# Graph attention, hypergraph and two aggregation layers on one core: VectorE reads an ended block's sums in PSUM, and part of the norm's small work moves to GpSimd

## The chip, the core and the metric

The kernel runs on one core of a Trainium2 chip. Five engines work side by side and meet through semaphores: TensorE (PE, matrix products into PSUM), VectorE (DVE), ScalarE (ACT), GpSimd (POOL, which also issues some DMAs) and SyncE (SP, which issues DMAs only). Each engine runs its own instructions strictly in order, so an instruction that waits holds up all that stand behind it on the same engine. The metric is the device time of one launch in microseconds (us); lower is better.

## What is computed

Four layers over 4096 nodes with 128 features; after each one a residual is added and every node is normalised (mean and variance over its 128 features). The change touches the first layer and the normalisation of the first three.

```python
# layer 0: two heads of 64 features, 4096 x 4096 weights per head
conv = einsum('nd,hdf->hnf', x, kernels)
scores = elu(a_self[:, :, None] + a_neigh[:, None, :])
mask = exp(adj * -1e10) * -1e10          # edge: 0, no edge: -1e10
p = softmax(scores + mask, axis=-1)
x = layernorm(x + concat_heads(p @ conv))
x = layernorm(x + (adj.T @ x) / adj.sum(axis=0)[:, None])                   # layer 1
x = layernorm(x + x @ w_self + (adj @ x) @ w_agg)                           # layer 2
x = layernorm(x + pair_norm(relu(x @ w3 + adj @ (x @ w3) + x @ w3_self)))   # layer 3
```

## The kernel before

The attention layer takes the first 491 us. The 4096 target nodes are cut into 4 blocks of 1024 (`BLOCKS`, `BW`); within a block, 32 *units* (`NT`) go over the source nodes, 128 at a time. There are 128 units, numbered here from 0 to 127, and blocks 0 to 3. `STOPS[g]` is the number of the first unit behind block g (32, 64, 96, 128). A unit handles both heads, h = 0 and 1, and does four things in a chain over four engines:

1. ScalarE (L647) makes exponentials of a head, 1024 columns, into PSUM (`e_half(h)`).
2. VectorE (L890, `raw`) takes a maximum and a minimum and puts 1024 columns into the ring `xring`, which holds `XB` = 6 units.
3. GpSimd (L380, `weights`) multiplies them by the adjacency mask. Where `cuts(n)` names a head, VectorE has already masked that head's first 512 columns (L883), ScalarE makes the head's exponentials in two halves, and GpSimd multiplies only the other 512. Head 0 is always cut; head 1 in every eighth unit (n % 8 == 7), 16 times in all. I call these the extra masks.
4. TensorE (L474, L482, `weigh`) accumulates the weighted features of both heads in PSUM banks 4 and 5, and the sums of the weights in bank 6.

When a block has ended, its results are finished while the next block's units run. The step numbers in one table line say how many units behind the stop each step comes, on the engine that does it, after (on TensorE: before) the work of that unit:

```python
SUMS_AT, BACK_AT, TAKE_AT, FINISH_AT, STATS_AT, NORMALISE_AT, LOW_AT = 2, 2, 4, 8, 11, 16, 22
```

ScalarE copies banks 4, 5, 6 to `oT` (`sums`, L659). TensorE transposes them one after another into bank 7 (`back`, L494, three units in a row). ScalarE copies each transpose from PSUM to SBUF (`take`: L668 the sums of the weights to `den`, L673 a head to `att`). VectorE takes the reciprocal (L933), multiplies (L937, 1024 columns, both inputs in SBUF) and adds the result to the nodes `xn` (L940, both inputs in SBUF), one step behind each of three units. Then comes the norm, `norm_step`, one step a unit: statistics (L905), their merging (L909), variance plus epsilon (L911) on VectorE; the power -0.5 on GpSimd (L371, `POWER_AT` = 12 units behind the stop); minus mean times that on VectorE (L915, the *shift*). ScalarE applies scale and shift (L687) and writes the fp16 high part (L694); VectorE writes the low part (L922). Behind the last block these steps run without units between them.

GpSimd also issues the DMAs that turn the adjacency matrix into fp8 (`cast`, L358) ahead of set units (`CAST_AT`); SyncE loads the masks from there, transposed, into a ring (L282).

The other layers use the same `norm_step`, for 4 tiles of nodes at a time, beside the long products of TensorE (L514, L567).

## Time and profile before

| what | us |
|---|---|
| median of 3 runs (899.70 to 901.37) | 900.51 |
| the profiled execution, whole | 901.05 |
| its span, first to last instruction | 899.2 |
| attention, to the start of L514 on TensorE | 491.3 |
| VectorE busy over the span | 553.6 |
| GpSimd busy over the span | 462.5 |
| TensorE busy over the span | 785.9 |

The profile gives each instruction a start and a duration. A timeline row reads: start, duration, engine, line, operation, output tile and input tiles, how many instructions are merged, and in brackets the engine's idle time ahead of it and what ended that. Instructions of one engine overlap a little at their ends, so the distance between two starts is what a step costs; the durations add up to slightly more. The share of busy time over the whole span mixes the attention layer with three layers that have other limits, so it has to be read by stage.

### The profile page before, as it was taken

How to read it: one execution, taken by the hardware profiler on the slowest of the kernel's cores; microseconds unless marked ns; L12 is line 12 of the kernel's file. 1: busy time of each engine (PE TensorE's matmuls, PEld its weight loads, DVE VectorE, ACT ScalarE, POOL GpSimd, SP SyncE). 2: the span in 40 equal slices, each digit the busy share in tenths (PEclk: the TensorE clock that was granted, in tenths of full speed). 3: DMA queues.
4: the chain of work that ended last, by engine and by line, in shares of the span. 5: the costliest groups of instructions: out<-in, count | busy, mean ns of one | idle time of the engine just before them, and what ended most of it. 6: DMA issues, size and time to landing. Idle time of an engine off the chain costs nothing.

```text
span 899.2 us, 12326 instructions
## 1 busy us (share of the span) xinstructions
PE 785.9 (87%) x4582; PEld 344.2 (38%) x4582; DVE 553.6 (62%) x925; ACT 456.5 (51%) x651; POOL 462.5 (51%) x312
## 2 busy tenths in 40 slices
PE   6688889969889698797899999999999999999950
PEld 6111112212112111121113888885555555555530
DVE  4799997999999999989996353323112120010137
ACT  2788887769788687886975222121131221101024
POOL 1899999889999899988996000000000000000003
PEclk9799999979999999999899999999999999999985
DMA  9757989969889393440000254548576474764302
GB/s 165 78 68 129 102 92 112 127 110 132 88 169 94 71 114 51 108 127 1 0 1 12 72 160 146 175 106 187 94 153 129 111 169 93 141 141 102 86 0 93
DMA packets 249987, 92.40 MB, mean 103 GB/s; under 512 B 199312, under 2 KB 244048, under 8 KB 249936
## 3 DMA queue, kind: packets, MB, share of 16 engines
q1 hardware_dynamic: 236848, 74.75, 35.7%
q0 software_dynamic: 12672, 16.78, 20.4%
q8 instruction: 31, 0.51, 0.2%
q10 hardware_dynamic: 416, 0.20, 0.1%
q14 instruction: 20, 0.16, 0.1%
HBM read 89.59 MB, written 18.91 MB: 121 GB/s over the span
## 4 chain that ended last, share of the span: by engine, by line
PE 50%; DVE 24%; issue 9%; ACT 7%; POOL 7%; DMA 2%; POOLq 0%; SPq 0%; DVEq 0%; ACTq 0%
PE ps L567 25%; DVE xring L890 15%; PE ps L514 13%; POOL xring L380 5%; ACT ps L647 5%; DVE ps L883 5%; PE ps L474 5%; PE ps L482 3%; DMA xn<-in_x 2%; PE ps L588 2%; PE ps L589 2%; DVE shift_n L915 1%; PE ps L577 1%; PE ps L494 1%; POOL xring L412 1%
## 5 line engine op out<-in xcount | busy, mean ns | idle before, releaser
L380 POOL TENSOR_TENSOR xring<-xring,mring 128x512 f32<-128x512 f32 (+1 forms) x256 | 406.8, 1617 | 22.3 <-DVE xring L890 20.5
L647 ACT ACTIVATE ps<-ea_row,e_bias,sc 128x512 f32<-128x512 f32 (+1 forms) x400 | 340.2, 890 | 78.9 <-DVE xring L890 78.7
L890 DVE SCALAR_TENSOR_TENSOR xring<-ea_row,floor_r,ps 128x1024 f32<-128x1024 f32 x256 | 317.9, 1278 | 7.2 <-DVE ps L883 0.9
L474 PE MATMUL ps<-xring,convx 128*64 128x512 f32 x1024 | 260.3, 631 | 70.9 <-POOL xring L380 64.5
L474 PEld LDWEIGHTS ps<-xring,convx 128*64 128x64 f32 x1024 | 64.4, 140 | 257.0 <-POOL xring L380 149.3
L371 POOL TENSOR_TENSOR rstd<-var,minus_half 128x4 f32<-128x4 f32 (+1 forms) x20 | 22.7, 1137 | 239.6 <-DVE var L911 239.6
L482 PE MATMUL ps<-xring,eb 128*32 128x512 f32 x1024 | 139.9, 619 | 0.0
L514 PE MATMUL ps<-parts_a,stream 128*128 128x257 f16 x1024 | 114.1, 274 | 0.0
L567 PE MATMUL ps<-stream,ea_row 128*128 128x512 fp8e4 x512 | 113.0, 379 | 0.0
L567 PE MATMUL ps<-stream,parts_a 128*128 128x512 fp8e4 x512 | 113.0, 379 | 0.0
L761 ACT ACTIVATE xring<-ps 128x512 f32<-128x512 f32 x16 | 9.6, 597 | 197.6 <-PE ps L567 197.6
L883 DVE SCALAR_TENSOR_TENSOR ps<-ps,mring 128x512 f32<-128x512 f32 x144 | 99.6, 692 | 12.9 <-ACT ps L647 12.6
L514 PEld LDWEIGHTS ps<-parts_a,stream 128*128 128x128 fp8e4 x1024 | 100.0, 98 | 14.1 <-issue 0.8
L687 ACT ACTIVATE xn<-xn,shift_n,rstd 128x128 f32<-128x128 f32 (+1 forms) x96 | 39.9, 483 | 69.5 <-DVE shift_n L915 69.5
L1010 DVE TENSOR_SCALAR convx<-ps 128x512 f32 (+1 forms) x8 | 5.5, 692 | 111.5 <-PE ps L589 111.5
L567 PEld LDWEIGHTS ps<-stream,parts_a 128*128 128x128 f16 x512 | 50.2, 98 | 57.0
L567 PEld LDWEIGHTS ps<-stream,ea_row 128*128 128x128 f16 x512 | 50.1, 98 | 57.1
L408 POOL TENSOR_TENSOR pn<-pn,minus_half 128x1 f32<-128x1 f32 x1 | 0.5, 549 | 134.6 <-DVE pn L1042 134.6
L482 PEld LDWEIGHTS ps<-xring,eb 128*32 128x32 f32 x1024 | 20.4, 109 | 110.0 <-issue 110.0
L922 DVE SCALAR_TENSOR_TENSOR parts_a<-xn,parts_a (+2 forms) x12 | 11.2, 930 | 77.0 <-ACT parts_a L694 77.0
L588 PE MATMUL ps<-xring 128*128 128x128 f32 x128 | 24.9, 276 | 1.5 <-ACT xring L764 1.5
L915 DVE SCALAR_TENSOR_TENSOR shift_n<-mv,rstd 128x4 f32<-128x4 f32 (+1 forms) x20 | 12.4, 619 | 22.1 <-POOL rstd L371 22.1
(103 smaller groups left out, 367.2 us busy)
## 6 DMA issues: line engine op xcount, KB each, us to landing
stream<-adj SPq DMA_DIRECT2D x7, 2048.0 KB, 9.1
adj<-in_adj POOLq DMA_DIRECT2D x10, 1024.0 KB, 17.3
adj<-in_adj POOLq DMA_DIRECT2D x10, 512.0 KB, 12.1
ea_row<-a_rows SPq DMA_DIRECT2D x6, 512.0 KB, 5.4
xn<-in_x SPq DMA_DIRECT2D x4, 512.0 KB, 9.1
out<-xn SPq DMA_DIRECT2D x8, 256.0 KB, 2.1
stream<-adj SPq DMA_DIRECT2D x1, 1536.0 KB, 6.4
adj<-in_adj POOLq DMA_DIRECT2D x4, 256.0 KB, 15.3
```

What stands on the lines that cost most here:

```text
L371: nc.gpsimd.tensor_tensor(rstd[:, own], var[:, own], minus_half[:, 0:1].broadcast_to([P, tiles]), ALU.pow).then_inc(chain, 1)
L380: nc.gpsimd.tensor_tensor(rest, rest, mask_of(n, cols), ALU.mult).then_inc(p_made, 1)
L474: last = nc.tensor.matmul(ps[c * F:(c + 1) * F, 4 + h, :], convx[:, u, h, :], xring[:, n % XB, r * GW:(r + 1) * GW], start=u == 0, stop=u ...
L482: last = nc.tensor.matmul(ps[r * 32:(r + 1) * 32, DEN, :], eb[:, r // ROUNDS, u:u + 1].broadcast_to([P, 32]), xring[:, n % XB, r * GW:(r + ...
L514: last = nc.tensor.matmul(ps[:, 4 * slot + e, 0:2 * D + 1], stream[:, slot, t, first:first + 2 * P - 1:2], parts_a[:, t, :], start=t == 0, ...
L567: last = nc.tensor.matmul(ps[:, slot, :], parts[:, t, half * D:(half + 1) * D], stream_j[:, slot, t // 2, :, t % 2], start=t == 0 and half ...
L588: nc.tensor.matmul(ps[:, 4 + slot, cols], xT[:, slot, cols], w[:, 0, :], start=True, stop=False)
L647: nc.scalar.activation(e_half(h)[:, c0:c1], ea_row[:, b % 2, h, c0:c1], ACT.Exp, bias=e_bias[:, h, u:u + 1], scale=sc[:, h, u:u + 1]).then ...
L687: last = nc.scalar.activation(node, node, ACT.Identity, scale=rstd[:, at + i:at + i + 1], bias=shift_n[:, at + i:at + i + 1])
L883: nc.vector.scalar_tensor_tensor(out=cut, in0=cut, scalar=FINITE, in1=mask_of(n, slice(0, GW)), op0=ALU.min, op1=ALU.mult).then_inc(cut_ma ...
L890: nc.vector.scalar_tensor_tensor(out=xring[:, n % XB, h * BW:(h + 1) * BW], in0=ea_row[:, b % 2, h, :], scalar=floor_r[:, h, u:u + 1], in1 ...
L915: last = nc.vector.scalar_tensor_tensor(out=shift_n[:, own], in0=mv[:, own, 0], scalar=-1.0, in1=rstd[:, own], op0=ALU.mult, op1=ALU.mult)
```

## The change

Four things are changed.

* ScalarE's `take` is gone, and the buffers `att` and `den` with it. VectorE's `finish` now reads the transposes in PSUM: a reciprocal (bank to `rden`), then per head a multiplication in place in PSUM and an addition of PSUM to `xn`, each over 512 columns. The three steps come 5, 7 and 10 units behind the stop, and TensorE's transposes 2, 4 and 7 behind it, since bank 7 must be free again before the next one.
* The shift is now a GpSimd multiplication right behind the power. VectorE adds a small instruction, minus the mean, ahead of the variance, and no longer waits for the power or makes the shift. This holds for every use of `norm_step`.
* The norm's steps start 13 units behind the stop in place of 11, the power is 15 in place of 12, ScalarE's part 18 in place of 16 and the low part 24 in place of 22.
* The extra masks: every fourth unit of block 0 (8 of them) and every sixteenth of the later blocks (2 in each), 14 in all in place of 16. Unit 127 no longer has one.

```diff
-    POWER_AT = 12
-    SUMS_AT, BACK_AT, TAKE_AT, FINISH_AT, STATS_AT, NORMALISE_AT, LOW_AT = 2, 2, 4, 8, 11, 16, 22
+    POWER_AT = 15
+    SUMS_AT, BACK_AT, TAKE_AT, STATS_AT, NORMALISE_AT, LOW_AT = 2, (2, 4, 7), (5, 7, 10), 13, 18, 24
...
-            return (0, 1) if n % EIGHTH == EIGHTH - 1 else (0,)
+            return (0, 1) if n % (4 if n < NT else 16) == 3 else (0,)
...
                 nc.gpsimd.tensor_tensor(rstd[:, own], var[:, own], minus_half[:, 0:1].broadcast_to([P, tiles]), ALU.pow
+                                        ).then_inc(chain, 1)
+                pool.wait_ge(chain, count + 1)
+                pool.sem_inc(passed, 1)
+                nc.gpsimd.tensor_tensor(shift_n[:, own], minus_mean[:, own], rstd[:, own], ALU.mult
                                         ).then_inc(chain, 1)
...
-                    if 0 <= n - STOPS[g] - TAKE_AT < BACKS:
-                        take(g, n - STOPS[g] - TAKE_AT, BACK)
...
-                if k:
+                if 0 < k < POWER:
                     dve.wait_ge(chain, base + k)
...
                 elif k == 2:
+                    nc.vector.tensor_scalar(minus_mean[:, own], mv[:, own, 0], -1.0, None, ALU.mult)
                     last = nc.vector.tensor_scalar(var[:, own], mv[:, own, 1], EPS, None, ALU.add)
-                elif k == POWER:
+                else:
                     return
-                else:
-                    last = nc.vector.scalar_tensor_tensor(out=shift_n[:, own], in0=mv[:, own, 0], scalar=-1.0,
-                                                          in1=rstd[:, own], op0=ALU.mult, op1=ALU.mult)
...
+            def finish(g, k, bank):
+
+                dve.wait_ge(back_made, BACKS * g + k + 1)
+                if k == 0:
+                    sums = ps[:, bank, :].rearrange("p (i h c x) -> p h c i x", i=GT, h=HEADS, c=ROUNDS)
+                    nc.vector.reciprocal(rden[:].rearrange("p h (c i) -> p h c i", c=ROUNDS), sums[:, :, :, :, 0]
+                                         ).then_inc(back_taken, 1)
+                    dve.wait_ge(back_taken, BACKS * g + 1)
+                    return
+                h = k - 1
+                sums = ps[:, bank, :].rearrange("p (i c f) -> p c i f", i=GT, c=ROUNDS)
+                nc.vector.tensor_tensor(sums, sums, rden[:, h, :].rearrange("p (c i) -> p c i", c=ROUNDS).unsqueeze(3)
+                                        .broadcast_to([P, ROUNDS, GT, F]), ALU.mult).then_inc(scaled, 1)
+                nodes = xn[:, g * BT:(g + 1) * BT, h * F:(h + 1) * F].rearrange("p (c i) f -> p c i f", c=ROUNDS)
+                dve.wait_ge(scaled, HEADS * g + k)
+                nc.vector.tensor_tensor(nodes, nodes, sums, ALU.add).then_inc(back_taken, 1)
```

VectorE behind the end of block 0, before: from the reciprocal behind unit 40 to the addition behind unit 42.

```order
L933 RECIPROCAL rden<-den 128x16
L883 SCALAR_TENSOR_TENSOR ps<-ps,mring 128x512
L890 SCALAR_TENSOR_TENSOR xring<-ea_row,floor_r,ps 128x1024 x2
L937 TENSOR_TENSOR att<-att,rden 128x1024
L883 SCALAR_TENSOR_TENSOR ps<-ps,mring 128x512
L890 SCALAR_TENSOR_TENSOR xring<-ea_row,floor_r,ps 128x1024 x2
L940 TENSOR_TENSOR xn<-xn,att 128x1024
```

VectorE at the same place in the changed kernel (its own line numbers: L868 and L875 are the former L883 and L890): the reciprocal stands behind unit 37, the two steps of head 0 behind unit 39, those of head 1 behind unit 42.

```order
L918 RECIPROCAL rden<-ps 128x16
L868 SCALAR_TENSOR_TENSOR ps<-ps,mring 128x512
L875 SCALAR_TENSOR_TENSOR xring<-ea_row,floor_r,ps 128x1024 x2
L868 SCALAR_TENSOR_TENSOR ps<-ps,mring 128x512
L875 SCALAR_TENSOR_TENSOR xring<-ea_row,floor_r,ps 128x1024 x2
L924 TENSOR_TENSOR ps<-ps,rden 128x2x4x64
L928 TENSOR_TENSOR xn<-xn,ps 128x8x64
...
L924 TENSOR_TENSOR ps<-ps,rden 128x2x4x64
L928 TENSOR_TENSOR xn<-xn,ps 128x8x64
```

The two instructions of 1024 columns with both inputs in SBUF have become four of 512 columns with one input in PSUM.

VectorE, the small steps of block 0's norm, before: the variance behind unit 45, the shift behind unit 47.

```order
L911 TENSOR_SCALAR var<-mv 128x8
L883 SCALAR_TENSOR_TENSOR ps<-ps,mring 128x512
L890 SCALAR_TENSOR_TENSOR xring<-ea_row,floor_r,ps 128x1024 x2
L883 SCALAR_TENSOR_TENSOR ps<-ps,mring 128x512
L890 SCALAR_TENSOR_TENSOR xring<-ea_row,floor_r,ps 128x1024
L883 SCALAR_TENSOR_TENSOR ps<-ps,mring 128x512
L890 SCALAR_TENSOR_TENSOR xring<-ea_row,floor_r,ps 128x1024
L915 SCALAR_TENSOR_TENSOR shift_n<-mv,rstd 128x8
```

The same in the changed kernel, behind unit 47, with the merging of the statistics ahead of them.

```order
L894 BN_AGGR mv<-st 128x2 x8
L868 SCALAR_TENSOR_TENSOR ps<-ps,mring 128x512
L875 SCALAR_TENSOR_TENSOR xring<-ea_row,floor_r,ps 128x1024 x2
L896 TENSOR_SCALAR minus_mean<-mv 128x8
L897 TENSOR_SCALAR var<-mv 128x8
L868 SCALAR_TENSOR_TENSOR ps<-ps,mring 128x512
L875 SCALAR_TENSOR_TENSOR xring<-ea_row,floor_r,ps 128x1024 x2
```

The shift has left VectorE, two small instructions with one input stand side by side, and unit 47 has lost its extra mask.

## Rows read from the trace of the kernel before

**Rows 1.** Windows: us, busy PE, PEld, DVE, ACT, POOL, then PEclk, DMA share, GB/s.

```profile
28.00:134.00 106.00, 85.82 (x453) 18.93 (x455) 101.56 (x101) 87.61 (x105) 104.73 (x73) 0.94 0.76 92
134.00:256.00 122.00, 104.75 (x558) 23.64 (x556) 114.75 (x123) 91.81 (x115) 113.65 (x76) 0.94 0.85 111
...
372.00:491.30 119.30, 104.39 (x556) 23.70 (x552) 110.11 (x123) 91.42 (x116) 106.50 (x67) 0.96 0.14 40
```

**Rows 2.** Groups by shape: shapes, count, busy us, mean ns, idle before.

```profile
L890 DVE SCALAR_TENSOR_TENSOR xring<-ea_row,floor_r,ps 128x1024 f32<-128x1024 f32 x256 | 317.9, 1278 | 7.2 <-DVE ps L883 0.9
L380 POOL TENSOR_TENSOR xring<-xring,mring 128x1024 f32<-128x1024 f32 x112 | 246.8, 2204 | 0.7
L380 POOL TENSOR_TENSOR xring<-xring,mring 128x512 f32<-128x512 f32 x144 | 166.6, 1161 | 21.6 <-DVE xring L890 20.5
L883 DVE SCALAR_TENSOR_TENSOR ps<-ps,mring 128x512 f32<-128x512 f32 x144 | 99.6, 692 | 12.9 <-ACT ps L647 12.6
L940 DVE TENSOR_TENSOR xn<-xn,att 128x1024 f32<-128x1024 f32 x4 | 5.1, 1266 | 0.0
L982 DVE TENSOR_TENSOR xring<-xring,ps 128x512 f32<-128x512 f32 x8 | 5.5, 686 | 28.0 <-ACT xring L738 28.0
```

**Rows 3.** VectorE's timeline: first instruction of units 32, 33, 64 and 96.

```profile
134.13 0.69 DVE L883 SCALAR_TENSOR_TENSOR ps<-ps,mring 128x512 f32<-128x512 f32 x1
137.25 0.69 DVE L883 SCALAR_TENSOR_TENSOR ps<-ps,mring 128x512 f32<-128x512 f32 x1
...
256.07 0.69 DVE L883 SCALAR_TENSOR_TENSOR ps<-ps,mring 128x512 f32<-128x512 f32 x1
...
372.58 0.69 DVE L883 SCALAR_TENSOR_TENSOR ps<-ps,mring 128x512 f32<-128x512 f32 x1
```

**Rows 4.** Chain of waits near the end of block 3: start, us, what.

```profile
473.72 1.54 POOL xring L380
...
476.95 1.43 POOL xring L380
```

**Rows 5.** VectorE's timeline: idle ahead of units 35, 38, 99 and 101.

```profile
147.09 0.70 DVE L883 SCALAR_TENSOR_TENSOR ps<-ps,mring 128x512 f32<-128x512 f32 x1 [3.52 <-ACT ps L647]
...
158.18 0.70 DVE L883 SCALAR_TENSOR_TENSOR ps<-ps,mring 128x512 f32<-128x512 f32 x1 [1.59 <-ACT ps L647]
...
382.55 0.70 DVE L883 SCALAR_TENSOR_TENSOR ps<-ps,mring 128x512 f32<-128x512 f32 x1 [0.53 <-ACT ps L647]
...
389.97 0.70 DVE L883 SCALAR_TENSOR_TENSOR ps<-ps,mring 128x512 f32<-128x512 f32 x1 [1.03 <-ACT ps L647]
```

**Rows 6.** Lines 937, 915, 911: ns min/median/max, first and last start; attention only for 915, 911.

```profile
L937 DVE TENSOR_TENSOR att<-att,rden x4: 1226/1308/3956, 171.9 to 499.1; 128x1024 f32<-128x1024 f32 x4
...
L915 DVE SCALAR_TENSOR_TENSOR shift_n<-mv,rstd x3: 1402/4087/4109, 198.6 to 431.6; 128x8 f32<-128x8 f32 x3
...
L911 DVE TENSOR_SCALAR var<-mv x3: 164/165/165, 191.5 to 424.6; 128x8 f32<-128x8 f32 x3
...
  POOL rstd L371: 4.9, 3
```

**Rows 7.** Two one-input instructions in the prologue, 2 and 64 columns: ns.

```profile
L857 DVE TENSOR_SCALAR guard<-top x1: 170/170/170, 24.8 to 24.8; 128x2 f32<-128x2 f32 x1
...
L862 DVE TENSOR_SCALAR stream<-stream x1: 195/195/195, 25.3 to 25.3; 128x64 f32<-128x64 f32 x1
```

**Rows 8.** Timeline at the end of attention.

```profile
485.20 1.28 DVE L890 SCALAR_TENSOR_TENSOR xring<-ea_row,floor_r,ps 128x1024 f32<-128x1024 f32 x1
...
488.46 1.94 PE L474 MATMUL ps<-xring,convx 128*64 128x512 f32 x8
...
491.33 1.95 PE L514 MATMUL ps<-parts_a,stream 128*128 128x257 f16 x16
```

**Rows 9.** Timeline, where layer 2 begins on TensorE and its last input arrives.

```profile
606.08 13.98 PE L567 MATMUL ps<-stream,ea_row 128*128 128x512 fp8e4 x64
...
615.96 0.69 DVE L922 SCALAR_TENSOR_TENSOR ea_row<-xn,ea_row  x1 [2.87 <-ACT ea_row L694]
```

More of the change, by code:

```diff
@@ L43, in build @@
     PIECES = HEADS * ROUNDS
-    EIGHTH = 8
     LT = 8
@@ L150, in build @@
         minus_half = sb("minus_half", [P, 1])
-        rden = sb("rden", [P, BT, HEADS])
+        minus_mean = sb("minus_mean", [P, 2 * LT])
+        rden = sb("rden", [P, HEADS, BT])
         deg = sb("deg", [P, 4, GT])
@@ L198, in build @@
         back_taken = sem("back_taken")
-        added = sem("added")
+        scaled = sem("scaled")
         att_chain = [sem(f"att_chain{g}") for g in range(NT // LT)]
@@ L236, in cuts @@
         def cuts(n):
-            return (0, 1) if n % EIGHTH == EIGHTH - 1 else (0,)
+            return (0, 1) if n % (4 if n < NT else 16) == 3 else (0,)
+        CUTS = [sum(len(cuts(k)) for k in range(n)) for n in range(UNITS)]
         def cuts_before(n):
-            return n + n // EIGHTH
+            return CUTS[n]
         def e_before(n, h=0):
@@ L502, in _ @@
                 for g in range(BLOCKS - 1):
-                    if 0 <= n - STOPS[g] - BACK_AT < BACKS:
-                        if g == 0 and n == STOPS[0] + BACK_AT:
+                    if n - STOPS[g] in BACK_AT:
+                        if g == 0 and n == STOPS[0] + BACK_AT[0]:
                             pe.wait_ge(eaT_ready, 1)
-                        back(g, n - STOPS[g] - BACK_AT, BACK)
+                        back(g, BACK_AT.index(n - STOPS[g]), BACK)
                 weigh(n)
@@ L729, in _ @@
             sums(BLOCKS - 1)
-            for k in range(BACKS):
-                take(BLOCKS - 1, k, (BACK, 4, 5)[k])
             finish(BLOCKS - 1)
@@ L958, in _ @@
                 for g in range(BLOCKS - 1):
-                    k = n - STOPS[g] - FINISH_AT
-                    if 0 <= k < 3:
-                        finish(g, k)
+                    if n - STOPS[g] in TAKE_AT:
+                        finish(g, TAKE_AT.index(n - STOPS[g]), BACK)
                     k = n - STOPS[g] - STATS_AT
@@ L966, in _ @@
                         finish_low(g)
-            for k in range(3):
-                finish(BLOCKS - 1, k)
+            for k in range(BACKS):
+                finish(BLOCKS - 1, k, (BACK, 4, 5)[k])
             for k in range(NORM):
```

29 lines of the change are left out of this document (1 added, 28 removed).

## The prediction

> **What bounds the kernel now.** I read the busy time by stretch first, block by block [rows 1], since the whole-span shares mix attention with layers that run on TensorE alone. In block 0 (28 to 134 us) GpSimd is busy for 104.7 of 106.0 us and VectorE for 101.6: GpSimd sets the pace, VectorE hardly less. In block 1 (134 to 256) VectorE has 114.8 and GpSimd 113.7 of 122.0, in block 3 VectorE 110.1 and GpSimd 106.5, with 5 us of tail in which VectorE has nothing left. TensorE has 104.4 of 119.3. So in attention two engines are near their limit, a little apart, and each time one of them stands still the time is hardly won back.
>
> Next the pace of a unit. VectorE begins unit 32 at 134.13 and unit 33 at 137.25: 3.12 us for a unit without an extra mask [rows 3]. GpSimd's fell due 3.23 us apart where nothing else was in the way [rows 4]. An extra mask costs VectorE one L883 of 0.69 us, 0.72 with the gap, and saves GpSimd 2.20 - 1.16 = 1.04 us [rows 2].
>
> Then what a block costs beyond its units. The starts of units 32, 64, 96 [rows 3] and the end of VectorE's last L890 at 485.20 + 1.28 = 486.48 [rows 8] give blocks of 121.9, 116.5 and 113.9 us. Their own 32 units are 32 x 3.12 + 4 x 0.72 = 102.7 us. So 19.2, 13.8 and 11.2 us are work and waits of the block that has ended. This is the share that the change works on, and two things in it stand out. VectorE waits for ScalarE's exponentials 3.52 and 1.59 us in block 1, and 0.53 and 1.03 us in block 3 [rows 5]; ScalarE itself is late there: its `sums` and `take` stand ahead of those exponentials in its order, and both wait for TensorE. And VectorE's instructions with two SBUF inputs are stretched: L915, on 8 columns, took 1.40, 4.09 and 4.11 us, while L911, on as many columns with one input, took 0.165; L937 took 3.96 us once and 1.31 at the median [rows 6].
>
> **The change part by part, in VectorE's time.**
>
> Extra masks: four more in block 0, +4 x 0.72 = +2.9 us; two fewer in each later block, -6 x 0.72 = -4.3. Sum -1.4. In block 0 VectorE is ahead of GpSimd, which in turn gets 4 x 1.04 = 4.2 us earlier to the end of block 0: the masks move work from the engine that is late to the one that is ahead.
>
> The finish of a block: out go L937 (3.96 + 1.31 + 1.31), three L940 of 1.27 and three small reciprocals; with the overlaps off, 5.3 us in block 1 and 2.6 in blocks 2 and 3, taking 0.25 for a reciprocal on both sides. In come two multiplications in PSUM and two additions from PSUM, of 512 columns each. The trace has no multiplication with a broadcast input in PSUM. The nearest rows are L883, which reads and writes PSUM beside one SBUF input, at 0.69 us, and L982, which adds PSUM to SBUF, at 0.69 us [rows 2]. Half of L940 (0.63) is the lower bound, and L940's full 1.27, if PSUM ran at half the pace, the upper. I take 0.69 since the shape is the same: 4 x 0.69 + 0.25 and a little for the waits between them, 3.1 us a block. Sum (3.1 - 5.3) + 2 x (3.1 - 2.6) = -1.2 us; with the upper bound it would be +5.8.
>
> The shift: out go 1.40 + 4.09 + 4.11 = 9.6 us in blocks 1 to 3 [rows 6], 9.4 without overlap; in comes one more instruction like L911, 0.1 us each after overlap. Sum -9.1 us. GpSimd takes the shift: its price is not in the trace. By L380's two shapes it is between 0.1 us (what is left of 1.16 us at no columns) and 1.2. I count 0.5 a block, on GpSimd alone. The variance now stands just ahead of its use by GpSimd, which stood idle for it 4.9 us in all [rows 6]; now GpSimd has unit 47's (79's, 111's) work to do meanwhile.
>
> ScalarE's waits: without `take`, ScalarE no longer waits for TensorE's transposes, so the 1.59 us of unit 38 and the 1.03 us of unit 101 go, and the like of it in block 2. The 3.52 us at unit 35 came from `sums`, which wait for the last products of block 0, and those were late because GpSimd was late; with GpSimd 4.2 us earlier and VectorE 2.9 later they have 7.1 us more, so I expect what an undisturbed `sums` costs, the 0.53 of unit 99. That is -3.0 - 1.6 in block 1 and -1.0 in each of blocks 2 and 3: -6.6 us. The waits are not gone from the program: VectorE now waits itself for a transpose, three units after TensorE is to make it; ScalarE had two. I count nothing for it, because TensorE lags by less than three units where GpSimd keeps up.
>
> The end: unit 127 loses its extra mask, so behind VectorE's last result GpSimd has 2.20 us to do in place of 1.16, with TensorE waiting: +1.0.
>
> Behind attention (408 us) I count nothing. VectorE and ScalarE do the norms beside TensorE's long products. The nearest place is the start of layer 2: its first product starts at 606.08, takes 13.98 us and needs the last eighth of its inputs at 606.08 + 7/8 x 13.98 = 618.3; they are there at 615.96 + 0.69 = 616.65 [rows 9]. The slack of 1.7 us covers a longer norm chain (0.1 us for the added instruction, at most 1.1 for GpSimd in place of VectorE).
>
> Sum: -1.4 - 1.2 - 9.1 - 6.6 + 1.0 = -17.3 us. The profiled execution took 901.05 us (span 899.2), which is 0.5 above the median of the runs. 901.05 - 17.3 - 0.5 = **883.2 us**.
>
> Does GpSimd allow that? It stood idle 21.6 us ahead of L380 [rows 2] and 4.9 ahead of the power [rows 6]. It gets two more masks' worth of work (2.1 us) and three shifts (1.5). If it never stood idle again, it would end 26.5 - 3.6 = 22.9 us sooner. So it permits 17.3, but not much more: 901.05 - 22.9 - 0.5 = 877.7 us is about the floor.
>
> **The rivals.**
>
> *The stall only changes its instruction.* The change replaces one instruction that could be held up by GpSimd by a pair of one-input instructions that now run while GpSimd is busy. Whether those can be held up the trace does not show: each time L911 ran in attention, GpSimd was idle and waiting for it [rows 6]. For it speaks that such an instruction reads two columns at a time: 62 columns more cost 195 - 170 = 25 ns [rows 7], 0.4 ns each, where L890 against L883 pays 586 ns for 512, 1.1 ns each [rows 2]. The Trainium skill, "VectorE: DVE Perf Modes", section "What auto-detection actually checks", says that a one-source operation with both sides in SBUF and even counts uses both read ports; and "SBUF — State Buffer", section "Who interferes with whom", that such an instruction and one with two SBUF inputs both need the port pair that GpSimd uses, while one with a single SBUF input in the plain mode does not. By that rule the four PSUM instructions are safe and the pair is not. Against the rival: L937 and L940, which stood directly behind a unit's second L890 as the pair will, took 1.3 us in five cases of six, so an instruction at that place mostly slips in between two of GpSimd's. Price: one wait per block like the mean of the three L915, 9.6 / 3 - 0.16 = 3.0 us, so +9.1: 892.3 us. If the wait were no longer than L915's shortest, +3.7: 886.9.
>
> *Slower than before: both instructions of the pair wait, and each as long as the longest L915.* That is six waits of 4.11 - 0.16 = 3.95 us, +23.7: 906.9 us. It decides from (902.3 - 883.2) / 6 = 3.2 us a wait on. Against it: after the first has its turn, the second is directly behind it, and of the six long two-input instructions just named only one was held up for over 2 us [rows 6].
>
> *VectorE waits for the transposes.* The ring lets VectorE be six units ahead of TensorE; at the take of unit 37 it may be as far ahead as TensorE having finished unit 31, while the transpose stands behind unit 33. Two units, 6.4 us, less the 3.1 of unit 37 itself, at worst 3.3 a take, and 9.9 if all of a block's takes met it. With 5 us in each block: +15, 898 us. For it speaks the lag behind block 0, where ScalarE's waits were largest [rows 5]; against it that GpSimd gets 4.2 us earlier there, and in blocks 2 and 3 ScalarE's wait of about 1 us at a distance of two units fits easily into three.
>
> *GpSimd's idle time closes completely*: the floor above, 878 us. For it speaks that VectorE's remaining waits are small ones that follow from ScalarE's, which may vanish with `take`.
>
> **How the numbers follow.** Forecast, 880 to 887 with the middle at 883: 0.60. The floor side, 876 to 880: 0.14. The stall moves (887 to 895): 0.15. Transposes late (around 898): 0.05. Slower, 903 to 907: 0.04. The rest, 0.02, lies within 0.2% of no change. A measurement of this kernel can tell 0.2% (1.8 us) from no change. The multiplication's upper bound (+7) ends at 890 and is in the range. From 876 to 893 the range holds the forecast, the floor and most of the moved stall. Faster by over 0.2%: 0.94; within 0.2%: 0.02; slower: 0.04.
>
> **What would show it.** In the profile of the changed kernel: the two new kinds of 512-column instructions at 0.69 us with a small spread; no wait of VectorE for ScalarE over 1 us behind a block's end; blocks 1 to 3 each about 110 us long, from 122, 117 and 114; GpSimd idle for VectorE clearly under 20 us; attention ending near 474 us, and the rest of the program still 408 us. Wrong would be: minus-mean and variance at 1 to 4 us (the first rival); VectorE idle with a TensorE transpose as releaser; a new wait of TensorE in layer 2 for the norm's low part, which would say that the slack of 1.7 us did not cover GpSimd's shift.

## The result, and the profile of the changed kernel

The changed kernel takes **888.26 us** (median of 4 runs, 887.64 to 888.46) against 900.48 us before (899.7 to 901.37). The ratio is 0.9863, with a 95% interval of 0.9846 to 0.988. So it is 12.2 us faster. The forecast was 17.3 us and 883.2 us; the measured time is 5.1 us above it, inside the range of 876 to 893 but above the forecast's own band of 880 to 887. The profiled execution has a span of 886.3 us, 12.9 less than before.

Busy time by stretch (length, then PE, PEld, DVE, ACT, POOL with their counts, granted TensorE clock, DMA share, GB/s). The cuts are the starts of units 64 and 96 on VectorE and the end of attention.

```profile
28.00:134.00 106.00, 88.06 (x467) 19.33 (x467) 101.90 (x103) 87.13 (x107) 103.69 (x75) 0.94 0.76 94
134.00:249.00 115.00, 100.35 (x540) 22.73 (x540) 112.70 (x125) 90.38 (x112) 109.52 (x74) 0.97 0.89 121
249.00:361.00 112.00, 99.24 (x520) 22.60 (x516) 109.74 (x123) 89.90 (x112) 106.68 (x72) 0.94 0.64 93
361.00:478.60 117.60, 104.50 (x567) 23.76 (x566) 109.42 (x123) 89.72 (x111) 106.55 (x68) 0.97 0.17 41
478.60:886.30 407.70, 373.61 (x2390) 240.13 (x2388) 101.19 (x402) 85.23 (x186) 28.72 (x38) 0.96 0.52 120
```

Against [rows 1]: attention ends at 478.5 in place of 491.3. What comes behind takes 407.7 us, as before (899.2 - 491.3 = 407.9). The whole gain is therefore in attention, and so is the shortfall.

VectorE's timeline of the changed kernel (start us, length us, engine, line, operation, tiles, shape, count): the starts of units 32, 64, 96 and 127. Behind them stands TensorE's first product of the next layer, which ends attention.

```profile
136.61 0.69 DVE L868 SCALAR_TENSOR_TENSOR ps<-ps,mring 128x512 f32<-128x512 f32 x1
...
249.66 0.69 DVE L868 SCALAR_TENSOR_TENSOR ps<-ps,mring 128x512 f32<-128x512 f32 x1
...
361.15 0.69 DVE L868 SCALAR_TENSOR_TENSOR ps<-ps,mring 128x512 f32<-128x512 f32 x1
...
469.47 0.69 DVE L868 SCALAR_TENSOR_TENSOR ps<-ps,mring 128x512 f32<-128x512 f32 x1
```

```profile
478.49 1.95 PE L519 MATMUL ps<-parts_a,stream 128*128 128x257 f16 x16
```

Unit 32 starts 2.5 us later than in [rows 3], since block 0 has four more masks on VectorE. Unit 64 starts 6.4 us earlier, unit 96 11.4 us, unit 127 13.1 us (469.47 against 482.55).

The groups of the changed kernel by shape within attention (28 to 479 us) that answer to [rows 2] and [rows 6]: line, engine, operation, tiles, shapes, count, busy us, mean ns, idle before with its releaser. Line 868 is VectorE's mask (883 before), 875 its instruction on the exponentials (890), 385 GpSimd's mask (380), 905 the low part (922).

```profile
L868 DVE SCALAR_TENSOR_TENSOR ps<-ps,mring 128x512 f32<-128x512 f32 x142 | 98.3, 692 | 4.7 <-ACT ps L652 4.6
L905 DVE SCALAR_TENSOR_TENSOR parts_a<-xn,parts_a 128x1024 f16<-128x1024 f32 x3 | 13.4, 4451 | 0.0
...
L924 DVE TENSOR_TENSOR ps<-ps,rden 128x512 f32<-128x512 f32 x6 | 4.2, 693 | 0.0
L928 DVE TENSOR_TENSOR xn<-xn,ps 128x512 f32<-128x512 f32 x6 | 4.1, 686 | 0.2
...
L896 DVE TENSOR_SCALAR minus_mean<-mv 128x8 f32<-128x8 f32 x3 | 0.7, 226 | 0.0
L897 DVE TENSOR_SCALAR var<-mv 128x8 f32<-128x8 f32 x3 | 0.5, 158 | 0.0
```

```profile
L385 POOL TENSOR_TENSOR xring<-xring,mring 128x512 f32<-128x512 f32 x142 | 164.3, 1163 | 19.9 <-DVE xring L875 19.5
...
L376 POOL TENSOR_TENSOR shift_n<-minus_mean,rstd 128x8 f32<-128x8 f32 x3 | 0.6, 204 | 0.5 <-POOL rstd L372 0.5
```

The four PSUM instructions have the price that the prediction gave them (693 and 686 ns for 0.69 us). The minus-mean and the variance are short (226 and 158 ns). VectorE's idle time for ScalarE fell from 12.6 to 4.6 us. One row stands out: the low part, which the prediction does not name. Here is the same line in both kernels, for blocks 1 to 3 (ns min/median/max, first and last start us); the kernel before comes first, the changed one second.

```profile
L922 DVE SCALAR_TENSOR_TENSOR parts_a<-xn,parts_a x3: 1454/1459/1461, 225.2 to 455.5; 128x1024 f16<-128x1024 f32 x3
```

```profile
L905 DVE SCALAR_TENSOR_TENSOR parts_a<-xn,parts_a x3: 3908/3950/5494, 222.4 to 447.0; 128x1024 f16<-128x1024 f32 x3
```

The same instruction on the same data went from 4.4 us in three calls to 13.4 us: **+9.0 us**. It reads two tensors in SBUF. What stood beside it on GpSimd shows in the timelines of both engines. First the kernel before, in block 1:

```profile
225.18 1.46 DVE L922 SCALAR_TENSOR_TENSOR parts_a<-xn,parts_a 128x1024 f16<-128x1024 f32 x1
...
224.38 1.17 POOL L380 TENSOR_TENSOR xring<-xring,mring 128x512 f32<-128x512 f32 x1
...
225.50 3.12 POOL L380 TENSOR_TENSOR xring<-xring,mring 128x1024 f32<-128x1024 f32 x1
```

Then the changed kernel, in block 2:

```profile
335.47 3.95 DVE L905 SCALAR_TENSOR_TENSOR parts_a<-xn,parts_a 128x1024 f16<-128x1024 f32 x1
...
335.07 1.17 POOL L385 TENSOR_TENSOR xring<-xring,mring 128x512 f32<-128x512 f32 x1
...
336.19 2.15 POOL L385 TENSOR_TENSOR xring<-xring,mring 128x1024 f32<-128x1024 f32 x1
```

In both, VectorE's instruction comes while GpSimd works on the half piece of a unit. Before, that piece ends 0.37 us after VectorE's start (224.38 + 1.17 - 225.18). VectorE then has its turn, and it is GpSimd's next instruction that is long: 3.12 us against a mean of 2.20 [rows 2]. In the changed kernel the piece ends 0.77 us after VectorE's start, GpSimd goes straight on with the 1024 columns, and VectorE has its turn only behind those. In these rows it is GpSimd's place relative to VectorE, some 0.4 us of it, that differs.

Call **lag** the time from the end of VectorE's last instruction on a unit to the end of GpSimd's last on the same unit. Where GpSimd waits for each unit it is 2.28 us, its smallest value (1.30 for a unit with an extra mask). Just ahead of the low part it was 2.28 to 2.29 us before (units 53, 85, 117) and 2.64 to 2.68 now (units 55, 87, 119). It is larger now because GpSimd does the power and the shift, 1.66 + 0.20 us, without having stood idle ahead of them, and because a unit without an extra mask adds 0.1 us to the lag where one with it takes 1.6 off. The new places of the masks leave none between unit 51 and the low part.

### The profile page after: what moved, and what is told of

Its sections match the earlier page's. It is cut to its first block, busy times and chain, and to the rows that moved or that the text cites. A ratio compares the mean times of both kernels' runs of the same rounds, so it can differ in the third digit from the quotient of the medians.

```text
span 886.3 us, 12323 instructions
## 1 busy us (share of the span) xinstructions
PE 784.9 (89%) x4582; PEld 343.9 (39%) x4582; DVE 548.0 (62%) x931; ACT 450.2 (51%) x637; POOL 459.6 (52%) x332
## 3 DMA queue, kind: packets, MB, share of 16 engines
q0 software_dynamic: 12672, 16.78, 20.6%
## 4 chain that ended last, share of the span: by engine, by line
PE 45%; DVE 31%; ACT 10%; issue 8%; POOL 3%; DMA 2%; POOLq 0%; DVEq 0%; SPq 0%; ACTq 0%
PE ps L572 25%; DVE xring L875 20%; PE ps L519 13%; ACT ps L652 7%; DVE ps L868 7%; POOL xring L385 2%; DMA xn<-in_x 2%; PE ps L593 2%; PE ps L594 2%; PE ps L479 1%; ACT xn L676 1%; PE ps L487 1%; PE ps L582 1%; POOL xring L417 1%; ACT mring L771 1%
## 5 line engine op out<-in xcount | busy, mean ns | idle before, releaser
L385 POOL TENSOR_TENSOR xring<-xring,mring 128x512 f32<-128x512 f32 (+1 forms) x256 | 400.3, 1597 | 20.6 <-DVE xring L875 19.5
L875 DVE SCALAR_TENSOR_TENSOR xring<-ea_row,floor_r,ps 128x1024 f32<-128x1024 f32 x256 | 317.8, 1279 | 6.1 <-DVE ps L868 0.5
L868 DVE SCALAR_TENSOR_TENSOR ps<-ps,mring 128x512 f32<-128x512 f32 x142 | 98.3, 692 | 4.7 <-ACT ps L652 4.6
L905 DVE SCALAR_TENSOR_TENSOR parts_a<-xn,parts_a (+2 forms) x12 | 20.1, 1679 | 90.4 <-ACT parts_a L683 90.4
L905 DVE SCALAR_TENSOR_TENSOR ea_row<-xn,ea_row (+1 forms) x8 | 5.5, 692 | 35.1 <-ACT ea_row L683 35.1
## 6 DMA issues: line engine op xcount, KB each, us to landing
adj<-in_adj POOLq DMA_DIRECT2D x10, 1024.0 KB, 17.3
```

What stands on the lines that cost most here:

```text
L385: nc.gpsimd.tensor_tensor(rest, rest, mask_of(n, cols), ALU.mult).then_inc(p_made, 1)
L868: nc.vector.scalar_tensor_tensor(out=cut, in0=cut, scalar=FINITE, in1=mask_of(n, slice(0, GW)), op0=ALU.min, op1=ALU.mult).then_inc(cut_ma ...
L875: nc.vector.scalar_tensor_tensor(out=xring[:, n % XB, h * BW:(h + 1) * BW], in0=ea_row[:, b % 2, h, :], scalar=floor_r[:, h, u:u + 1], in1 ...
L905: nc.vector.scalar_tensor_tensor(out=parts[:, bass.ds(t0, tiles), D:2 * D], in0=xn[:, bass.ds(t0, tiles), :], scalar=HL, in1=parts[:, bass ...
```

## The experiments

Theory A was formed from these rows: the low part is long because of the lag at which it meets GpSimd, and the shift and the masks matter to it only through the lag. Theory B: it is long because of its new place in the program, or because the shift is on GpSimd at all. Beside these runs the kernel before took 900.77 us (beside the runs of the changed kernel with late masks, with old masks, with two probes and with the low part out of PSUM), 901.17 (beside those with one part alone and the one with a probe at the low part) and 900.82 (beside the shift with the low part out of PSUM, its control, and one late mask). In four versions, the ones named with the low part out of PSUM or with a probe at its place, that part of blocks 0 to 2 is computed from whatever stands in a PSUM bank: they leave out the true low part, their results are off, and they serve only to read times.

**The masks of the later blocks moved ahead of the low part.** Same instructions on every engine, other places.

```diff
-            return (0, 1) if n % (4 if n < NT else 16) == 3 else (0,)
+            return (0, 1) if (n % 4 == 3 if n < NT else n % NT in (19, 24)) else (0,)
```

> The changed kernel with the two extra masks of blocks 1 to 3 behind other units: 19 and 24 units into the block in place of 3 and 19. Same number of instructions on every engine. Theory A (lag): the low part took 5.49, 3.95 and 3.91 us in the changed kernel in place of 1.46 because it comes at a point where GpSimd is 2.7 to 3.0 us behind VectorE's end of a unit; where it was quick, before, GpSimd was 2.28 us behind, its smallest distance. An extra mask just ahead of the low part takes 1.7 us off that distance, so GpSimd is at its smallest distance again: low parts of 1.3 to 1.6 us each, and 8 to 9 us less in all, 879 to 881 us. Theory B: the low part is long because of its place (behind another unit) or because GpSimd now does the shift: low parts stay at 3.9 to 5.5 us and the time at 888 us.

Measured: **878.91 us** (878.25 to 879.44, 5 runs), ratio 0.9756 with an interval of 0.9742 to 0.9769. The low part and GpSimd in this run:

```profile
L905 DVE SCALAR_TENSOR_TENSOR parts_a<-xn,parts_a x3: 1221/1222/1272, 223.2 to 440.8; 128x1024 f16<-128x1024 f32 x3
```

```profile
332.06 1.22 DVE L905 SCALAR_TENSOR_TENSOR parts_a<-xn,parts_a 128x1024 f16<-128x1024 f32 x1
...
332.28 2.01 POOL L385 TENSOR_TENSOR xring<-xring,mring 128x512 f32<-128x512 f32 x1 [0.16 <-DVE xring L875]
```

The bracket at GpSimd's instruction says that it had caught up and waited 0.16 us for VectorE. The low parts take 3.7 us together in place of 13.4, so 9.6 less, and the kernel is 9.3 us faster than the changed one. The shift is still on GpSimd and the low part as late in the block as in the change: theory B falls. This version computes the same as the change and is faster than both kernels.

**The low part reads PSUM.** The second input comes from a bank of PSUM that does not hold the high part, so the true low part is left out.

```diff
-                low_part(att_high, g + 1, parts_a, g * LT, LT, parts1_ready)
+                dve.wait_ge(att_high, g + 1)
+                for k in range(2):
...
+                        in1=ps[:, BACK, :].rearrange("p (t d) -> p t d", t=GT), op0=ALU.mult, op1=ALU.subtract)
```

> The changed kernel, but the low part of the ended block (blocks 0 to 2) reads its second input from a PSUM bank in place of SBUF, in two instructions of 512 columns; its values are therefore not the low part (the last block's is untouched). Nothing else moves. If it is the two SBUF inputs that let GpSimd hold the instruction up (theories A and B), each of the two takes 0.69 us, 1.4 us a block, and the time falls by 7 to 9 us, to 879 to 881 us. If it is something else at that place (a wait for ScalarE's high part, a queue), the time stays at 888 us and the two instructions are long or stand behind a wait.

Measured: **878.18 us** (877.82 to 878.31, 5 runs). Both instructions of a block, in block 2:

```profile
330.68 1.28 DVE L944 SCALAR_TENSOR_TENSOR parts_a<-xn,ps 128x512 f16<-128x512 f32 x2
```

With one input in PSUM nothing is held up, at the same place and with the same lag (2.66 to 2.70 us just ahead of it). All six take 0.68 us, and 10.1 us are gained. So the loss needs two SBUF inputs and GpSimd's lag together. It was not a wait for ScalarE's high part, since this version waits for that too.

**The old places of the masks in the changed kernel.**

```diff
-            return (0, 1) if n % (4 if n < NT else 16) == 3 else (0,)
+            return (0, 1) if n % 8 == 7 else (0,)
```

> The changed kernel with the extra masks where they were before the change (units 7, 15, 23, 31 of every block). By the terms of the recorded sum the undo costs +1.4 us of VectorE's masks, up to 3 us of waits behind block 0 (GpSimd late again) and gives back 1.0 at the end: 888 + 0.5 to 888 + 3.5, if the low part stays at 3.9 to 5.5 us (theory B). Theory A (lag): the masks of units 15 and 23 of the block stand ahead of the low part (24 units in) and bring GpSimd to its smallest distance, so low parts of 1.3 to 1.6 us, which gives back 8 to 9 us: 880 to 883 us.

Measured: **887.31 us** (886.04 to 887.42, 4 runs). The low parts:

```profile
L905 DVE SCALAR_TENSOR_TENSOR parts_a<-xn,parts_a x3: 1285/1292/4142, 223.5 to 447.8; 128x1024 f16<-128x1024 f32 x3
```

Theory A was right in two blocks of three. In block 1 two DMA issues (1.57 us together) stand on GpSimd just ahead of the low part and put it back again, and the low part took 4.14 us; that these issues are the cause was not tested. The three give back 6.6 us, but the time fell by only 1.0: above the 880 to 883 that theory A had given, since one block missed and the old places cost more than counted, and below theory B's 888.5 to 891.5. VectorE's idle time for ScalarE rose from 4.6 to 7.4 us, the 3.5 us wait behind block 0 is back, and two more masks cost 1.4 us. Of the 5.6 us that the old places cost, 1.4 us stay unexplained. So in this kernel the new places of the masks are worth more than the prediction's -1.4 + 1.0 - 3.0, as long as they don't hold up the low part.

**Two small probes on VectorE in units where GpSimd lags by 4 us.**

```diff
+                    if n == STOPS[g] + (17, 18, 17)[g]:
+                        nc.vector.tensor_scalar(probe1[:], mv[:, own, 0], -1.0, None, ALU.mult)
+                    if n == STOPS[g] + (18, 17, 18)[g]:
+                        nc.vector.tensor_tensor(probe2[:], mv[:, own, 0], mv[:, own, 1], ALU.mult)
```

> The changed kernel with two added instructions of VectorE on 8 columns, both SBUF to SBUF, 17 and 18 units into blocks 1 to 3: one with one input (a product with a constant, the form of the minus-mean), one with two inputs (a product of two tensors); they change places from block to block. GpSimd is some 4 us behind there and busy throughout. First rival of the prediction: a one-input instruction in the mode that takes both read ports is held up like one with two: both kinds take 1 to 4 us. Other theory: only two SBUF inputs are held up: the one-input probe takes 0.16 to 0.23 us each time, the two-input probe 1 to 4 us. If neither is held up, 0.16 to 0.25 us both. The time itself rises by what the probes take, 1 to 12 us.

Measured: **882.48 us** (one run). It is 5.8 us *faster* than without the probes, against every theory on record. The probes of block 1, with one input (line 958) and with two (line 960), and the three of each kind:

```profile
199.14 1.16 DVE L958 TENSOR_SCALAR probe<-mv 128x8 f32<-128x8 f32 x1
...
203.32 0.18 DVE L960 TENSOR_TENSOR probe<-mv 128x8 f32<-128x8 f32 x1
```

```profile
L958 DVE TENSOR_SCALAR probe<-mv x3: 191/1139/1158, 199.1 to 419.6; 128x8 f32<-128x8 f32 x3
...
L960 DVE TENSOR_TENSOR probe<-mv x3: 176/195/1173, 203.3 to 423.8; 128x8 f32<-128x8 f32 x3
```

Whichever probe stands first, 17 units into the block, takes 1.14 to 1.17 us, and the one a unit later 0.18 to 0.20. The kind makes no difference: one input between SBUF and SBUF is held up like two. And each microsecond that VectorE loses there, GpSimd catches up: the lag at units 50, 82 and 114 is 3.29 to 3.32 us in place of 4.34 to 4.38, and just ahead of the low part it is 2.28 to 2.29 in place of 2.64 to 2.68. The low parts behind the probes took 1.62, 1.46 and 1.46 us, 8.8 less than in the changed kernel, for some 4.0 us of probes. **A held-up instruction of VectorE lets GpSimd catch up for the next one.**

**Only the shift.** The kernel before, with the minus-mean on VectorE and the shift on GpSimd.

```diff
-                    last = nc.vector.scalar_tensor_tensor(out=shift_n[:, own], in0=mv[:, own, 0], scalar=-1.0,
-                                                          in1=rstd[:, own], op0=ALU.mult, op1=ALU.mult)
...
+                nc.gpsimd.tensor_tensor(shift_n[:, own], minus_mean[:, own], rstd[:, own], ALU.mult
+                                        ).then_inc(chain, 1)
```

> The kernel before with one part of the change: the norm's shift on GpSimd (VectorE forms the minus-mean beside the variance), nothing else moved. The recorded sum gives this part -9.1 us: 891.4 us, with the low part as quick as before (1.46 us). Theory A (lag) says that VectorE's long shift was also what let GpSimd catch up ahead of the low part: without it GpSimd is further behind when the low part comes, so that the low part takes 3 to 5.5 us in most blocks and gives back 4 to 9 us of the 9.1: 892 to 900 us.

Measured: **904.66 us** (904.07 to 905.21, 4 runs), ratio 1.0044 with an interval of 1.0028 to 1.0061. The part that was to bring half of the gain makes the kernel slower when it is alone.

```profile
L925 DVE SCALAR_TENSOR_TENSOR parts_a<-xn,parts_a x3: 5018/6559/6857, 221.2 to 455.0; 128x1024 f16<-128x1024 f32 x3
```

```profile
221.24 6.86 DVE L925 SCALAR_TENSOR_TENSOR parts_a<-xn,parts_a 128x1024 f16<-128x1024 f32 x1
...
220.55 1.16 POOL L385 TENSOR_TENSOR xring<-xring,mring 128x512 f32<-128x512 f32 x1
...
221.68 2.13 POOL L385 TENSOR_TENSOR xring<-xring,mring 128x1024 f32<-128x1024 f32 x1
...
223.77 1.15 POOL L385 TENSOR_TENSOR xring<-xring,mring 128x512 f32<-128x512 f32 x1
...
224.89 2.12 POOL L385 TENSOR_TENSOR xring<-xring,mring 128x1024 f32<-128x1024 f32 x1
```

VectorE waits through four instructions of GpSimd, two whole units, and has its turn at 227.0. Without the long shift the lag at unit 48 is 5.9 us in place of 2.3. The three low parts take 18.4 us, 14.1 more than before, and the shift's 9.6 us are gone. Theory A was right in kind; its range ended at 900 because it took the low parts of the changed kernel as the longest possible.

**The same with the low part out of PSUM, and its control.** To the kernel with the shift on GpSimd, and to the kernel before as it is, this edit:

```diff
-                low_part(att_high, g + 1, parts_a, g * LT, LT, parts1_ready)
...
+                        in1=ps[:, BACK, :].rearrange("p (t d) -> p t d", t=GT), op0=ALU.mult, op1=ALU.subtract)
```

> The kernel before with the shift on GpSimd (as in the run that did this alone, 904.7 us) and the low part of blocks 0 to 2 reading a PSUM bank in place of the high part, in two instructions of 512 columns (its values are not the low part). The low parts took 6.86, 6.56 and 5.02 us in that run, 18.4 together; here 6 x 0.69 = 4.1. If the shift's recorded 9.1 us are real and were only given back by the low part, the time is 901.2 - 9.1 - 0.3 = 891.8 us (904.7 - 14.3 = 890.4 by the other way). Rival: something else is held up in its place (the copies' product, the high part), and the time stays above 896.

> The kernel before with only the low part of blocks 0 to 2 reading a PSUM bank in two instructions of 512 columns (its values are not the low part). There the low part is not held up (3 x 1.46 us), so both theories expect next to nothing: 4.1 - 4.4 = -0.3 us, 900.9 us. It is what the run with the shift on GpSimd and the same low part is to be compared with.

Measured: **892.45 us** (892.21 to 892.7, 4 runs) with the shift on GpSimd, and 900.16 us (899.04 to 901.02, 10 runs) for the control, whose interval against the kernel before, 0.9983 to 1.0002, holds no change. So the shift alone is worth 7.7 us where the low part can't be held up. What is missing from the 9.1 went to another instruction with two SBUF inputs, the product on ScalarE's copies, here in all four blocks:

```profile
L940 DVE TENSOR_TENSOR att<-att,rden x4: 1224/2627/4027, 172.2 to 490.7; 128x1024 f32<-128x1024 f32 x4
```

Its median is 2.6 us against 1.31 in [rows 6]: in block 2 it now took 4.03 us in place of 1.31, a loss of 2.7 us, of which smaller waits for ScalarE (11.2 us against 13.0 in the control) gave a part back. In the full change this product is gone.

**Only the finish out of PSUM.** `take` and its copies leave ScalarE; masks, shift and the places of the norm are as before.

```diff
-                    nc.vector.tensor_tensor(nodes, nodes, att[:], ALU.add).then_inc(added, 1)
...
+                nc.vector.tensor_tensor(nodes, nodes, sums, ALU.add).then_inc(back_taken, 1)
```

> The kernel before with one part of the change: VectorE takes the ended block's sums out of PSUM in two multiplications and two additions of 512 columns, ScalarE's copies are gone; masks, shift and the places of the norm's steps as before. By the recorded sum: -1.2 us for the finish, -3.6 for ScalarE's waits of about 1 us that the copies caused (the wait of 3.5 us for the sums behind block 0 stays, since GpSimd is as late as before): about 895.7 us. Theory A: VectorE's shift still stands ahead of the low part and is itself held up as before (1.4 to 4.1 us), the low part stays at 1.3 to 1.5 us; the same time. Rival: the waits only move to the transposes, and the time stays within 2 us of 900.5.

Measured: **892.94 us** (892.66 to 893.55, 4 runs), 8.2 us faster than before and 2.8 below what the recorded sum gave. VectorE up to 475 us:

```profile
L864 DVE SCALAR_TENSOR_TENSOR ps<-ps,mring 128x512 f32<-128x512 f32 x143 | 99.1, 693 | 7.9 <-ACT ps L648 7.6
L896 DVE SCALAR_TENSOR_TENSOR shift_n<-mv,rstd 128x8 f32<-128x8 f32 x3 | 9.6, 3193 | 0.0
...
L903 DVE SCALAR_TENSOR_TENSOR parts_a<-xn,parts_a 128x1024 f16<-128x1024 f32 x3 | 4.2, 1395 | 0.0
```

The idle time for ScalarE falls from 12.6 to 7.6 us, the shift still takes 9.6 us, and the low part stays quick. With the finish's own 2.0 us of busy time less, 7.0 of the 8.2 us are named. The finish is the part of the change that pays most by itself, and the lag just ahead of the low part stays at 2.28 us.

**Only the masks.**

```diff
-            return (0, 1) if n % EIGHTH == EIGHTH - 1 else (0,)
+            return (0, 1) if n % (4 if n < NT else 16) == 3 else (0,)
```

> The kernel before with one part of the change: the new places of VectorE's extra masks (eight in block 0, two in each later block). By the recorded sum: -1.4 us of masks, +1.0 at the end, -3.0 of the wait for the sums behind block 0: 897 us. Rival: GpSimd, with two more masks' work in each later block, gets further behind; VectorE's shift and the low part find it at another distance and change by 0 to 3 us each, to either side: 892 to 903 us, read from their durations.

Measured: **898.53 us** (897.66 to 900.53, 10 runs), ratio 0.9977 with an interval of 0.9967 to 0.9987: 2.6 us faster, 1.5 above the recorded sum and inside the range of the rival. All three kinds of instruction with two SBUF inputs changed their lengths in some block (shift, low part, product on the copies, the last over all four blocks):

```profile
L917 DVE SCALAR_TENSOR_TENSOR shift_n<-mv,rstd x3: 196/2127/6897, 194.1 to 427.6; 128x8 f32<-128x8 f32 x3
```

```profile
L924 DVE SCALAR_TENSOR_TENSOR parts_a<-xn,parts_a x3: 1459/1462/6459, 223.8 to 452.5; 128x1024 f16<-128x1024 f32 x3
```

```profile
L939 DVE TENSOR_TENSOR att<-att,rden x4: 1224/1658/5703, 170.6 to 495.8; 128x1024 f32<-128x1024 f32 x4
```

In attention the nine of them (three of a line) took 27.6 us against 20.6 before, and the fewer masks and waits gave more than that back. An edit that touches none of these instructions moves their length by up to 5 us: the low part of block 2 took 6.46 in place of 1.45 us, the shift 6.90 in place of 4.09 in block 1 and 0.20 in place of 4.11 in block 2. The lag ahead of the low parts was 2.29 us in blocks 1 and 3 and 5.20 in block 2.

The three parts alone give +3.5, -8.2 and -2.6 us, -7.3 in sum; together they give -12.2. The costs don't add: the traces show that each part changes the lag at which the others' instructions arrive. The fourth part, the later places of the norm's steps, has no run of its own, so its share of the difference is open.

**One input, at the very place of the low part.** The run with the low part out of PSUM, plus one product with a constant on 8 columns ahead of it.

```diff
+                nc.vector.tensor_scalar(probe1[:], ps[:, BACK, 0:LT] if g == 1 else mv[:, g % 2 * LT:g % 2 * LT + LT, 0],
+                                        -1.0, None, ALU.mult)
```

> The kernel of the run whose low part reads PSUM (its values are not the low part) with a product of 8 columns with a constant just ahead of it, at the very place where the changed kernel's low part was held up (24 units into blocks 1 to 3): input and output in SBUF in blocks 1 and 3, input in PSUM in block 2. If a one-input instruction between SBUF and SBUF is held up like one with two SBUF inputs, the probes of blocks 1 and 3 take about what the low part lost there, 3 to 4.5 us, and that of block 2 0.15 to 0.25 us; the time rises by 5 to 8 us over 878.2. If it only has to wait for the end of one GpSimd instruction, because it is short, blocks 1 and 3 show 0.3 to 1.5 us. If one input is never held up, all three take about 0.2 us.

Measured: **886.29 us** (one run), 8.1 us over the same without a probe.

```profile
222.09 4.46 DVE L942 TENSOR_SCALAR probe<-mv 128x8 f32<-128x8 f32 x1
...
335.47 0.16 DVE L942 TENSOR_SCALAR probe<-ps 128x8 f32<-128x8 f32 x1
...
444.39 2.87 DVE L942 TENSOR_SCALAR probe<-mv 128x8 f32<-128x8 f32 x1
```

An instruction with one input, 8 columns wide, is held up for 4.3 and 2.7 us where the low part was (5.49 and 3.91 us in all). With its input in PSUM it takes 0.16 us. This is the mechanism of the prediction's first rival, at another place. The Trainium skill, "VectorE: DVE Perf Modes", section "What auto-detection actually checks", and "SBUF — State Buffer", section "Who interferes with whom", say that a one-source instruction between SBUF and SBUF reads through both ports and so needs the pair that GpSimd uses. This run agrees, with 4.46 and 2.87 us against 0.16. It is one run.

**One late mask in place of two.**

```diff
-            return (0, 1) if (n % 4 == 3 if n < NT else n % NT in (19, 24)) else (0,)
+            return (0, 1) if (n % 4 == 3 if n < NT else n % NT == 24) else (0,)
```

> The changed kernel with one extra mask in each of blocks 1 to 3 in place of two, 24 units into the block, just ahead of the low part. VectorE does three masks less (-2.2 us against the run with masks at 19 and 24, 878.9 us), GpSimd 3.1 us more. Theory A (lag): without the mask at 19 GpSimd is about 4.3 us behind when it comes to the mask at 24, which leaves it 2.6 us or more behind, above its smallest distance of 2.28; so the low part is held up again in blocks 2 and 3, 3 to 4 us each, and the time is 882 to 886 us. Rival: one mask just ahead is enough, or the mask itself shields the low part: 876 to 878 us.

Measured: **882.37 us** (882.21 to 882.51, 4 runs), 3.5 us more than with two, inside the expectation of the lag. But only one low part was long, not two, and the variance of the pair was held up in its stead:

```profile
L905 DVE SCALAR_TENSOR_TENSOR parts_a<-xn,parts_a x3: 1219/1249/3476, 221.7 to 440.9; 128x1024 f16<-128x1024 f32 x3
```

```profile
300.54 2.17 DVE L897 TENSOR_SCALAR var<-mv 128x8 f32<-128x8 f32 x1
```

So the first rival can come true in a kernel that differs only in its masks: 2.17 us for the variance against 0.16, where the lag one unit ahead was 2.78 us in place of 2.55.

## Why the prediction came out as it did

The kernel is faster for the reasons named, and the time is in the range, but the working has one step that failed. The time fell not in the forecast's band (880 to 887) but in the one given to the first rival (887 to 895, a chance of 0.15). That it is 888 and not 892 is in part luck: VectorE's idle time fell 3.2 us more than counted and the finish gained 0.8 more, which covered up a good part of the 9.0 us lost. VectorE starts unit 127 13.1 us earlier. By the groups up to there:

| term, us | prediction | measured |
|---|---|---|
| shift off VectorE, minus-mean on it | -9.1 | -9.6 + 0.7 = -8.9 |
| VectorE idle (for ScalarE, TensorE, itself) | -6.6 | 11.5 - 21.3 = -9.8 |
| finish out of PSUM | -1.2 | 9.1 - 11.1 = -2.0 |
| extra masks (to unit 127) | -0.7 | -0.7 |
| low part | 0 (not named) | 13.4 - 4.4 = +9.0 |
| more instructions overlap by 0.08 each, rest | | -0.7 |
| sum to unit 127 | -17.6 | -13.1 |
| behind it: its mask -0.7, GpSimd's work | -0.7 + 1.0 | +0.2 |

- **The step that failed** is the one on the shift. It took L915's 9.1 us as gone with the instruction. They were VectorE's waits for GpSimd, and such a wait is also what brings GpSimd back to its smallest lag before the next instruction that it can hold up (before: 5.09 us at unit 47, ahead of the shift, and 2.28 at unit 48). The prediction did not ask which that is: the low part, seven units behind the shift, at 1.46 us in the trace. It paid the 9.0 us. The run with the shift alone shows this at its plainest (+3.5 us), the run with late masks shows that the 9 us are to be had. The new places of the masks have a share in it: with the old ones two of the three low parts were quick again, and the prediction did not ask what the masks do to the lag at which the low part comes.
- **The first rival** (the stall only changes its instruction) priced the move at +9.1 us and had the chance 0.15. Its price and its kind were right, the instruction was not: it named the minus-mean and the variance, which took 0.23 and 0.16 us here. They met GpSimd near the end of its half piece, because ahead of them GpSimd was at a small lag (2.53 us at unit 46). The rows below show it for block 1: the piece ended at 193.12 us. The argument against this rival, that instructions at that place mostly slip in, read a state of the two engines as if it belonged to the place.

```profile
192.92 0.23 DVE L896 TENSOR_SCALAR minus_mean<-mv 128x8 f32<-128x8 f32 x1
...
191.95 1.17 POOL L385 TENSOR_TENSOR xring<-xring,mring 128x512 f32<-128x512 f32 x1
```

- **ScalarE's waits**: right in kind and too small. The longest wait behind a block's end is 0.5 us, from 3.5. Unit 35's came out as the prediction had it (0.53 us). All of VectorE's idle time fell by 9.8 us against 6.6 counted, because the small waits went too, and this hid a third of the low part's loss.
- **The finish**: each instruction as priced, 0.69 us. The gain is 2.0 in place of 1.2 since the overlaps differ. While units ran, VectorE's idle time ahead of the new instructions was 0.2 us in all, so the rival of late transposes did not occur.
- **The end** came at the price of 1.0 us, within 0.1: from the start of unit 127 to the end of attention it is 9.0 us against 8.8, and the mask that went is worth 0.7 (0.2 + 0.7 = 0.9). **Behind attention** nothing changed, as counted.
- **What was to show it**: blocks 1 to 3 about 110 us each. They are 113.1, 111.5 and about 111.5, each long by its low part. GpSimd's idle time for VectorE was to be clearly under 20 us and is 19.5. This row said that something stood in GpSimd's favour once more; in the run with late masks it is 8.7 us. Attention ends at 478.5, not 474.
- **The floor** of 877.7 us, worked out from GpSimd's idle time, was not passed: with late masks the kernel took 878.9 us, and the version that leaves out the true low part 878.2.

What stays open is which of GpSimd's gaps VectorE gets. Where the lag one unit ahead was 2.4 us or less it got the first one (waits of at most 0.4 us), but for the low part with the old masks in block 1, ahead of which two DMA issues stood. At a larger lag it sometimes got the first (1.16 us for a probe), sometimes one behind four products (6.86 us), and sometimes it did not wait at all: the shift of block 2 took 0.20 us in the run with the masks alone, at a lag of 6.7 us. The runs give no rule for that.

## What to carry to other kernels

Where one engine can hold up another's instruction, as GpSimd does VectorE's here, the length of that instruction in the trace is a property of the moment, not of the instruction: before counting a stall as gone, list every later instruction of the same kind on that engine and ask at which distance the other engine will then be. A stall that goes can reappear in the next one, larger. One way out was worth 9.3 us here at no cost in work: let the other engine have its relief (here an extra mask) just ahead of the instruction. Giving the instruction an input in PSUM took the stall away too (10.1 us), but in a version that does not compute the low part. What it would cost to put the high part into PSUM is not shown.

## What the runs showed of the hardware

- An 8-column instruction with one input, SBUF to SBUF, waited 4.3 us for GpSimd; its twin with the input in PSUM took 0.16 us.
- VectorE waited through up to four instructions of GpSimd in a row (6.86 us). In the changed kernel the low part of block 1 stood from 222.43 for 5.49 us, and it did not get its turn while GpSimd issued two DMAs, though the next product began only at 223.59. In the run with late masks a low part ran beside such an issue: it stood from 223.21 for 1.27 us, and the issues ended at 223.62. So an issue alone does not always hold VectorE up; what made the difference is open. The first rows are of the changed kernel, the last two of the run with late masks.

```profile
222.43 5.49 DVE L905 SCALAR_TENSOR_TENSOR parts_a<-xn,parts_a 128x1024 f16<-128x1024 f32 x1
...
222.01 1.56 POOL L359 DMA_DIRECT2D adj<-in_adj  x2
223.59 3.25 POOL L385 TENSOR_TENSOR xring<-xring,mring 128x512 f32<-128x512 f32 x2
```

```profile
223.21 1.27 DVE L905 SCALAR_TENSOR_TENSOR parts_a<-xn,parts_a 128x1024 f16<-128x1024 f32 x1
...
222.06 1.56 POOL L359 DMA_DIRECT2D adj<-in_adj  x2
```

- Useless work can make a kernel faster: six probes of 4.0 us in sum shortened the changed kernel by 5.8 us (one run).
